# GpSimd writes the fake-quantised weights as bf16 integers itself; ScalarE no longer converts them

## The chip, the core and the metric

The kernel is one program on one core of a Trainium2 chip. The metric is the time of one execution on the device in microseconds (us). The engines of the core run their own instruction streams and meet at semaphores. The profile calls them PE (TensorE, matrix products and transposes through the array), DVE (VectorE), ACT (ScalarE), POOL (GpSimd) and SP (SyncE, which issues most DMAs). ACTq and SPq are DMA issues on those engines' queues.

## What is computed

A gated cross-attention block followed by a gated feed-forward block. The input is two sequences of 1024 rows of 256 values; the context has 64 rows for each. Cut to what matters:

```python
x = x + tanh(g_xattn) * xattn(layernorm(x), ctx, ctx, mask, Wq, bq, Wk, bk, Wv, bv, Wo, bo)   # 16 heads of 16
x = x + tanh(g_ffn)   * ffn(layernorm(x), ...)

def fake_quant_weight(w, bits=8):          # qmax = 127
    scale = max(abs(w)) / qmax
    return clip(round(w / scale), -qmax - 1, qmax) * scale

def qat_lora_linear(x, W, b, A, B):
    return x @ fake_quant_weight(W).T + b + 2.0 * (x @ A.T) @ B.T

h = gelu(qat_lora_linear(layernorm(x), W_fc, b_fc, A_fc, B_fc))     # 256 -> 1024
out = qat_lora_linear(h, W_proj, b_proj, A_proj, B_proj)            # 1024 -> 256
```

The two weight matrices of the feed-forward block are thus needed as integers between -128 and 127 (with their scale put on later), and transposed. They are quantised once, in the first chunk.

## The kernel before

The 2048 rows are worked on in four chunks of 512 (N = 512, T = 4 tiles of 128 rows); `c` is the chunk. Every engine has its program written out by hand, in its own function inside `flamingo_block`, and the order on each engine is the order of that code: no scheduler moves anything. An engine whose next instruction waits holds up all that is behind it. The eight PSUM banks are handed out in a fixed sequence (`bank_sequence`): PE claims a bank when its previous user has freed it, and signals `bank_full` when its result is there.

In the first chunk the quantising of the two weights is threaded between the attention's work:

- DVE finds the largest absolute value of each weight (lines 682 and 687), PE spreads it over the partitions (line 996), and DVE makes the reciprocal scale `wscale_inv` (line 698).
- POOL's `round_weights` works on each half of a weight, 128 partitions x 1024 values: line 335 multiplies by `wscale_inv` and adds `ROUNDER` (1.5 * 2^23, which rounds the value to an integer in fp32), line 337 clips with a minimum and a maximum. Both write fp32 in place, into `wfc_sb` or `wproj_sb`.
- ACT's `unround_wfc` (line 473) and `unround_wproj` (line 478) subtract `ROUNDER` from each half and write the integers as bf16 into `wfc_int` and `wproj_int`. These two have no memory of their own: `wfc_int` lies in the second half of `normed`, and `wproj_int` in the second half of `probsT`, and the profile names them so.
- PE transposes the integers half by half into PSUM: `transpose_wfc` (line 1006) and `transpose_wproj` (line 1027). ACT (lines 489 and 496) and, for the last half, DVE (line 767, `read_second_wprojT`) copy them into `wfcT` and `wprojT`.

`wproj_sb` also holds the input rows of chunks 2 and 3. SP issues their loads (line 258, 512 KB each) once both halves of `wproj_int` are written.

The work around the four conversions, in the order of the engines' code in chunk 0:

- ACT: ..., conversion of the first W_fc half, the logarithm and the inverse of the second softmax denominators (lines 444 and 448), conversion of the second W_fc half, copy of the first `wfcT` half (489), normalising of chunk 1's input (433), gating of a bias row (511), copy of the transposed input (409), and later the conversion of the first W_proj half, the copy of the first LoRA product (`t1`, line 632), the load of the GELU table (634), the conversion of the second W_proj half, and then GELU (527) and the high part of the hidden values (532), eight times.
- DVE beside the GELUs: the low part of hidden tile f (773), a row maximum of the next chunk's scores (727), and, after tile 0's, the copy of `wprojT` (767).
- POOL: both halves of W_fc; then the inverse deviations for chunk 1 (288, 292) and `mean_off` (301), for which ACT's normalising waits; then the second layer norm's deviations, both halves of W_proj, the split of a LoRA matrix, row additions (330), and `shift` (324) of the next chunk's scores.

Of the kernel before, what the change touches and what calls it, by code (L numbers as in the profile page):

```python
# [8 lines left out]
ALU = mybir.AluOpType  # L9
ACT = mybir.ActivationFunctionType  # L10
# [5 lines left out]
QMAX = 127.0  # L16

ROUNDER = 1.5 * 2.0**23
# [48 lines left out]
def flamingo_block(nc, x, ctx, mask, g_xattn, g_ffn, Wq, bq, Wk, bk, Wv, bv, Wo, bo,  # L67
# [5 lines left out]
    F = W_fc.shape[0]  # L73
# [5 lines left out]
    FC = F // P  # L79
# [15 lines left out]
    def nth(chunk, per_chunk, k=0):  # L95
        return chunk * per_chunk + (k + 1)

    with ExitStack() as stack:
# [3 lines left out]
        def sem(name):  # L102
            return stack.enter_context(nc.semaphore(name))
# [63 lines left out]
        wfc_int = normed[:, 1].rearrange("p t d -> p (t d)").bitcast(BF16).rearrange("p (f d) -> p f d", d=D)  # L167
        wproj_int = probsT[:, 1].rearrange("p j n -> p (j n)").bitcast(BF16)[:, 0:KD * F].rearrange("p (k f) -> p k f", f=F)
        wproj_halves = [wproj_sb[:, :, n * F // 2:(n + 1) * F // 2] for n in range(2)]
        wfc_halves = [wfc_sb[:, n * FC // 2:(n + 1) * FC // 2] for n in range(2)]  # L170
# [21 lines left out]
        wfc_max_ready, wproj_max_ready = sem("wfc_max_ready"), sem("wproj_max_ready")  # L192
        wmax_spread, wscale_ready = sem("wmax_spread"), sem("wscale_ready")
        lora_gain_ready = sem("lora_gain_ready")
        wfc_rounded, wfc_clipped, wfc_int_ready = (sem(f"wfc_{name}") for name in ("rounded", "clipped", "int_ready"))
        wproj_rounded, wproj_clipped, wproj_int_ready = (
            sem(f"wproj_{name}") for name in ("rounded", "clipped", "int_ready"))
        parts_high, parts_ready = sem("parts_high"), sem("parts_ready")
        aT_high, aT_ready = sem("aT_high"), sem("aT_ready")

# [66 lines left out]
        def _(pool):  # L267
# [62 lines left out]
                    nc.gpsimd.tensor_tensor(x_sb[c][:, tiles], x_sb[c][:, tiles],  # L330
                                            rows[:].unsqueeze(1).broadcast_to([P, 2, D]), ALU.add).then_inc(ready, 1)

            def round_weights(n, half, w, rounded, clipped):
                pool.wait_ge(wscale_ready, n + 1)
                nc.gpsimd.tensor_scalar(w, w, wscale_inv[:, n:n + 1], ROUNDER, ALU.mult, ALU.add).then_inc(rounded, 1)
                pool.wait_ge(rounded, half + 1)
                nc.gpsimd.tensor_scalar(w, w, ROUNDER + QMAX, ROUNDER - QMAX - 1, ALU.min, ALU.max).then_inc(clipped, 1)

            for pair in range(2):
                inverse_deviation(0, slice(2 * pair, 2 * pair + 2), pair + 1)  # L340
# [9 lines left out]
            for u in range(UNITS):  # L350
                shift(0, u)
            for half in range(2):
                round_weights(0, half, wfc_halves[half], wfc_rounded, wfc_clipped)
            inverse_deviation(0, slice(0, T), 3)
            mean_offsets(1)
            bfc_split()
# [1 line left out]
            for c in range(CHUNKS):  # L358
                if c == 1:
                    pool.wait_ge(normed_ready[0], nth(c, T, T - 1))  # L360
                    add_rows(c, bo_gated, x_bo_ready)
                if 0 < c < LAST:
                    inverse_deviation(0, slice(0, T), c + 3)
                    mean_offsets(c + 1)
                for pair in range(2):
                    inverse_deviation(1, slice(2 * pair, 2 * pair + 2), nth(c, 2, pair))
                if c == 0:
                    pool.wait_ge(normed_ready[1], T)
                    for half in range(2):
                        round_weights(1, half, wproj_halves[half], wproj_rounded, wproj_clipped)  # L370
                    bproj_split()
                    pool.wait_ge(rows_gated, 2)
                pool.wait_ge(normed_ready[1], nth(c, T, T - 1))
                add_rows(c, bproj_gated, x2_b_ready)
                if 0 < c < LAST:
                    pool.wait_ge(normed_ready[0], nth(c + 1, T, T - 1))
                    add_rows(c + 1, bo_gated, x_bo_ready)
                if c < LAST:
                    for u in range(UNITS):
                        shift(c + 1, u)  # L380

        @block.scalar
        def _(act):
# [84 lines left out]
                nc.scalar.activation(t2[:, (T - 1) * P:], bank("last_t2")[0:LR, P:2 * P], ACT.Copy)\  # L468
                    .then_inc(last_high_ready, 1)

            def unround_wfc(n):
                act.wait_ge(wfc_clipped, n + 1)
                nc.scalar.activation(wfc_int[:, n * FC // 2:(n + 1) * FC // 2], wfc_halves[n], ACT.Copy, bias=-ROUNDER)\
                    .then_inc(wfc_int_ready, 1)

            def unround_wproj(n):
                act.wait_ge(wproj_clipped, n + 1)
                nc.scalar.activation(wproj_int[:, :, n * F // 2:(n + 1) * F // 2], wproj_halves[n], ACT.Copy,
                                     bias=-ROUNDER).then_inc(wproj_int_ready, 1)

            def read_bfcT(n):
                key = ("bfcT", n)
                wait_full(act, key)
# [60 lines left out]
            def attention_first():  # L544
                exponentials(0, 0)
                exponentials(0, 1)
                place_values()
                exponentials(0, 2)
                exponentials(0, 3)
                exponentials(0, 4)  # L550
                exponentials(0, 5)
                log_denominators(0, 0)
                guess_inverse(0, 0)
                exponentials(0, 6)
                exponentials(0, 7)
                spread_a()
                unround_wfc(0)
                log_denominators(0, 1)
                guess_inverse(0, 1)
                unround_wfc(1)  # L560
                read_wfcT(0)
                normalise_input(1, range(T))
                gate_row(bproj_gated, 1)
                normed_transposed(1)
                read_wfcT(1)
                queries_out(1, 0)
# [43 lines left out]
            for c in range(CHUNKS):  # L610
                if c == 0:
                    attention_first()
                elif c < LAST:
                    attention_body(c)
                else:
                    attention_last(c)
                for k in range(KD):
                    key = ("x2T", c, k)
                    wait_full(act, key)
                    nc.scalar.activation(x2T_hi[:, k], bank(key), ACT.Copy).then_inc(x2hi_ready, 1)  # L620
                if c == 0:
                    read_bfcT(0)
                    read_bfcT(1)
                if c < LAST:
                    queries_out(c + 1, 1)
                if c == 0:
                    unround_wproj(0)
                key = ("lora1", c)
                wait_full(act, key)
                if c == 0:  # L630
                    act.wait_ge(lora_gain_ready, 1)
                nc.scalar.activation(t1[:], bank(key)[0:LR], ACT.Copy, scale=lora_gain[:, 0:1]).then_inc(t1hi_ready, 1)
                if c == 0:
                    act.preload_act_table(ACT.Gelu)
                    unround_wproj(1)
                for f in range(FC):
                    gelu(c, f)
                    hidden_high(c, f)
                    if c == 0 and f == 0:
                        read_first_wprojT()  # L640
                if c < LAST:
                    act.preload_act_table_set(EXP_AND_LN)
# [764 lines left out]
```

## Time and profile before

| | us |
|---|---|
| median of 3 runs | 185.97 |
| lowest and highest of them | 185.59 and 186.37 |
| the profiled execution, its own time | 185.64 |
| its span in the profile | 183.9 |

The profiled execution's time is 1.74 us longer than its span, which is what lies around the first and the last instruction seen. PE's granted clock was full in all 40 slices of the profile. The rows that matter are those of the timeline (which instruction starts when, and what released it) in two stretches of chunk 0: 25 to 36 us (W_fc) and 38 to 56 us (W_proj). An instruction that shows no idle time before it followed its engine's previous one; one with a bracket waited for the engine and line named.

### The profile page before, as it was taken

The page shows a single profiled execution, that of the slowest core. Times are in us where ns is not written, and L with a number is a line of the kernel's source. Part 1 is how long each engine was busy: PE and PEld are TensorE (multiplying, and loading weights), DVE is VectorE, ACT ScalarE, POOL GpSimd, SP SyncE. Part 2 cuts the span into 40 slices and gives each one's busy share as a digit, 9 for nine tenths or more (in the row PEclk, how much of TensorE's full clock was granted, in tenths as well). Part 3 has the DMA queues.
Part 4 walks back from the last instruction along what each step waited for, and adds up shares of the span by engine and source line. Part 5 has one row for each costly group of instructions (what it writes and reads, how often), then busy time and mean ns, then how long its engine had stood idle before and what let it go on. Part 6 is the DMA issues. An engine that isn't in the chain of part 4 may idle for free.

```text
span 183.9 us, 3416 instructions
## 1 busy us (share of the span) xinstructions
PE 174.2 (95%) x1255; PEld 132.4 (72%) x1255; DVE 132.2 (72%) x282; ACT 121.3 (66%) x218; POOL 80.9 (44%) x110
## 2 busy tenths in 40 slices
PE   6999889899989999999999999999999999899993
PEld 5677634657759938957789659768789369678992
DVE  2869999963899937765999578649995387735514
ACT  2362679878999868253998874456998821369740
POOL 3529888479551880373353800680718003500000
PEclk9999999999999999999999999999999999999999
DMA  5899100000510000010000001010000000000003
GB/s 174 233 333 328 29 0 5 2 0 2 182 49 0 0 4 28 29 32 29 2 0 4 0 0 59 1 57 0 5 0 0 0 30 31 30 29 4 0 0 114
DMA packets 10026, 8.38 MB, mean 46 GB/s; under 512 B 3181, under 2 KB 9738, under 8 KB 10010
## 3 DMA queue, kind: packets, MB, share of 16 engines
q1 hardware_dynamic: 9554, 8.03, 13.6%
q8 instruction: 10, 0.16, 0.4%
q10 hardware_dynamic: 456, 0.14, 0.4%
q14 instruction: 6, 0.05, 0.1%
HBM read 6.07 MB, written 2.10 MB: 44 GB/s over the span
## 4 chain that ended last, share of the span: by engine, by line
PE 71%; DVE 18%; DMA 4%; issue 2%; ACT 1%; SPq 1%; POOL 1%; DVEq 0%; POOLq 0%
PE ps L1144 17%; PE ps L1122 9%; PE ps L1126 8%; PE ps L1098 6%; PE ps L1072 6%; PE ps L945 5%; DMA wfc_sb<-in_L_ffn_W_fc 4%; PE ps L1135 4%; PE ps L1061 4%; PE ps L1081 3%; DVE shifted L721 3%; DVE row_max L727 3%; PE ps L936 2%; PE ps L1088 2%; PE ps L1112 2%
## 5 line engine op out<-in xcount | busy, mean ns | idle before, releaser
L324 POOL TENSOR_TENSOR shifted<-shifted,row_max 128x512 f32<-128x512 f32 x32 | 32.8, 1043 | 31.6 <-DVE row_max L727 31.3
L1144 PE MATMUL ps<-wprojT,h_hi 128*128 128x288 f32 x120 | 34.1, 309 | 0.0
L1144 PE MATMUL ps<-wprojT,h_lo 128*128 128x288 f32 x120 | 32.5, 295 | 0.0
L527 ACT ACTIVATE ps<-ps,bias_cols,wscale 128x512 f32<-128x512 f32 x32 | 23.8, 745 | 5.2 <-PE ps L1135 5.2
L773 DVE TENSOR_TENSOR h_lo<-ps,h_hi 128x512 fp32r<-128x512 f32 x32 | 22.1, 689 | 6.5 <-ACT h_hi L532 6.4
L1144 PEld LDWEIGHTS ps<-wprojT,h_hi 128*128 128x128 f32 x120 | 22.6, 189 | 0.3
L1144 PEld LDWEIGHTS ps<-wprojT,h_lo 128*128 128x128 f32 x120 | 22.6, 188 | 0.2
L439 ACT ACTIVATE probsT<-ps 128x512 f32<-128x512 f32 x32 | 17.9, 596 | 6.9 <-PE ps L1072 6.6
L1122 PE MATMUL ps<-x2T_hi,wfcT 128*128 128x512 f32 x64 | 20.7, 413 | 0.7 <-DVE h_lo L773 0.7
L721 DVE TENSOR_TENSOR shifted<-ps,mask_neg 128x512 f32<-128x512 f32 x32 | 20.6, 682 | 0.1
L727 DVE TENSOR_REDUCE row_max<-shifted 128x8 f32<-128x512 f32 x32 | 20.4, 677 | 0.0
L532 ACT ACTIVATE h_hi<-ps 128x512 fp32r<-128x512 f32 x32 | 19.1, 598 | 1.0
L1126 PE MATMUL ps<-x2T_lo,wfcT 128*128 128x512 f32 x64 | 19.8, 400 | 0.0
L1072 PE MATMUL ps<-ident,shifted 128*128 128x128 f32 x128 | 17.7, 277 | 1.3 <-ACT probsT L439 1.0
L1072 PEld LDWEIGHTS ps<-ident,shifted 128*128 128x128 f32 x128 | 14.1, 140 | 5.4 <-issue 2.9
L288 POOL TENSOR_TENSOR var_eps<-moments,epsilon 128x2 f32<-128x2 f32 (+1 forms) x13 | 2.5, 196 | 33.2 <-DVE moments L662 33.2
L1098 PE MATMUL ps<-wo_sb,oT 128*128 128x256 f32 x64 | 15.1, 384 | 0.4 <-DVE oT L739 0.4
L452 ACT ACTIVATE t_rows<-ps,lora_gain 128x128 f32<-128x128 f32 x15 | 5.5, 369 | 14.1 <-PE ps L1144 14.1
L1122 PEld LDWEIGHTS ps<-x2T_hi,wfcT 128*128 128x128 f32 x64 | 11.3, 188 | 4.8 <-DVE h_lo L773 1.1
L945 PE MATMUL ps<-xnT,wq_sb 128*128 128x512 f32 x28 | 13.4, 599 | 0.7 <-ACT xnT L409 0.7
L1126 PEld LDWEIGHTS ps<-x2T_lo,wfcT 128*128 128x128 f32 x64 | 11.8, 188 | 2.9
L1098 PEld LDWEIGHTS ps<-wo_sb,oT 128*128 128x128 f32 x64 | 11.7, 190 | 2.7 <-DVE oT L739 1.3
(158 smaller groups left out, 329.4 us busy)
## 6 DMA issues: line engine op xcount, KB each, us to landing
wfc_sb<-in_L_ffn_W_fc SPq DMA_DIRECT2D x2, 512.0 KB, 7.6
wproj_sb<-in_L_ffn_W_proj SPq DMA_DIRECT2D x1, 1024.0 KB, 8.8
wproj_sb<-in_x SPq DMA_DIRECT2D x2, 512.0 KB, 5.2
out<-x_front SPq DMA_DIRECT2D x8, 128.0 KB, 1.7
out<-wproj_sb SPq DMA_DIRECT2D x8, 128.0 KB, 1.7
x_front<-in_x SPq DMA_DIRECT2D x2, 256.0 KB, 3.5
x_front<-in_x SPq DMA_DIRECT2D x1, 512.0 KB, 7.2
wk_sb<-in_L_xattn_Wk SPq DMA_DIRECT2D x1, 256.0 KB, 4.1
```

Source lines behind the costliest of these rows:

```text
L324: nc.gpsimd.tensor_tensor(scores, scores, row_max[:, u].unsqueeze(2).broadcast_to([P, HH, KC]), ALU.subtract)\
L527: nc.scalar.activation(bank(key), bank(key), ACT.Gelu, bias=bfc_cols[:, f:f + 1], scale=wscale[:, 0:1])\
L532: nc.scalar.activation(h_hi[:, f], bank(("up", c, f)), ACT.Copy).then_inc(h_hi_ready, 1)
L721: nc.vector.tensor_tensor(shifted[:, u], bank(key).rearrange("p (t j k) -> p t j k", t=T, j=2), mask_neg[:, tiles].unsqueeze(2).broadcast_ ...
L727: nc.vector.tensor_reduce(row_max[:, u], shifted[:, u].rearrange("p t j k -> p (t j) k"), AX_X, ALU.max)\
L773: nc.vector.tensor_tensor(h_lo[:, f], bank(key), h_hi[:, f].bitcast(F32), ALU.subtract)\
L945: last = nc.tensor.matmul(dst, wq_sb[:, k, m * P:(m + 1) * P], xnT[:, k], start=(k == 0), stop=(k == KD - 1))
L1072: last = nc.tensor.transpose(dst[:, t * P:(t + 1) * P], shifted[:, u, t].rearrange("p j k -> p (j k)"), ident[:])
L1098: last = nc.tensor.matmul(dst[:, t % 2 * D:(t % 2 + 1) * D], oT[:, m, t * P:(t + 1) * P], wo_sb[:, m], start=(m == 0 and t % 2 == 0), stop ...
L1122: nc.tensor.matmul(dst, wfcT[:, k, f * P:(f + 1) * P], x2T_hi[:, k], start=(k == 0), stop=False)
L1126: nc.tensor.matmul(bank(("up", c, f)), wfcT[:, k, f * P:(f + 1) * P], x2T_lo[:, k], start=False, stop=False)
L1144: last = nc.tensor.matmul(dst[:, 0:DOWN], h[:, f, t * P:(t + 1) * P], wprojT[:, f], start=(f == 0 and n == 0), stop=(f == FC - 1 and n == ...
```

## The change

POOL's second operation keeps the minimum, and in place of the maximum adds `-ROUNDER`; its output is the bf16 integer tile itself. (With a scale taken from the largest absolute value, no rounded value lies below -127.) ACT's two functions and their four calls are gone, and with them the semaphores between POOL and ACT; POOL's second operation signals `wfc_int_ready` and `wproj_int_ready`, for which PE and SP wait.

```diff
+            def round_weights(n, half, w, integers, rounded, ready):
                 pool.wait_ge(wscale_ready, n + 1)
                 nc.gpsimd.tensor_scalar(w, w, wscale_inv[:, n:n + 1], ROUNDER, ALU.mult, ALU.add).then_inc(rounded, 1)
                 pool.wait_ge(rounded, half + 1)
-                nc.gpsimd.tensor_scalar(w, w, ROUNDER + QMAX, ROUNDER - QMAX - 1, ALU.min, ALU.max).then_inc(clipped, 1)
+                nc.gpsimd.tensor_scalar(integers, w, ROUNDER + QMAX, -ROUNDER, ALU.min, ALU.add).then_inc(ready, 1)
...
             for half in range(2):
-                round_weights(0, half, wfc_halves[half], wfc_rounded, wfc_clipped)
+                round_weights(0, half, wfc_halves[half], wfc_int[:, half * FC // 2:(half + 1) * FC // 2],
+                              wfc_rounded, wfc_int_ready)
...
-                        round_weights(1, half, wproj_halves[half], wproj_rounded, wproj_clipped)
+                        round_weights(1, half, wproj_halves[half],
+                                      wproj_int[:, :, half * F // 2:(half + 1) * F // 2], wproj_rounded, wproj_int_ready)
...
-            def unround_wfc(n):
-                act.wait_ge(wfc_clipped, n + 1)
-                nc.scalar.activation(wfc_int[:, n * FC // 2:(n + 1) * FC // 2], wfc_halves[n], ACT.Copy, bias=-ROUNDER)\
-                    .then_inc(wfc_int_ready, 1)
-
-            def unround_wproj(n):
-                act.wait_ge(wproj_clipped, n + 1)
-                nc.scalar.activation(wproj_int[:, :, n * F // 2:(n + 1) * F // 2], wproj_halves[n], ACT.Copy,
-                                     bias=-ROUNDER).then_inc(wproj_int_ready, 1)
...
-                unround_wfc(0)
                 log_denominators(0, 1)
                 guess_inverse(0, 1)
-                unround_wfc(1)
...
-                if c == 0:
-                    unround_wproj(0)
...
                     act.preload_act_table(ACT.Gelu)
-                    unround_wproj(1)
```

No instruction changes its place among the others on any engine: POOL has as many as before, ACT four fewer. On ACT, in chunk 0 from the last query copy to the second GELU (bank_fullN is the signal that PE has filled bank N; wproj_clipped is POOL's), before:

```order
L420 ACTIVATE qT<-ps,bias_cols 128x512 [waits bank_full3]
L478 ACTIVATE probsT<-wproj_sb 128x2x512 [waits wproj_clipped]
L632 ACTIVATE t<-ps,lora_gain 128x512 [waits lora_gain_ready,bank_full5]
L634 ACT_TABLE_LOAD
L478 ACTIVATE probsT<-wproj_sb 128x2x512 [waits wproj_clipped]
L527 ACTIVATE ps<-ps,bias_cols,wscale 128x512 [waits bank_full7]
L532 ACTIVATE h_hi<-ps 128x512 [waits hidden_ready]
L496 ACTIVATE wprojT<-ps 128x4x256 [waits bank_full0]
L527 ACTIVATE ps<-ps,bias_cols,wscale 128x512 [waits bank_full4]
```

and the same place now, with the changed kernel's line numbers:

```order
L422 ACTIVATE qT<-ps,bias_cols 128x512 [waits bank_full3]
L620 ACTIVATE t<-ps,lora_gain 128x512 [waits lora_gain_ready,bank_full5]
L622 ACT_TABLE_LOAD
L519 ACTIVATE ps<-ps,bias_cols,wscale 128x512 [waits bank_full7]
L524 ACTIVATE h_hi<-ps 128x512 [waits hidden_ready]
L488 ACTIVATE wprojT<-ps 128x4x256 [waits bank_full0]
L519 ACTIVATE ps<-ps,bias_cols,wscale 128x512 [waits bank_full4]
```

Only the two L478 rows are gone; the first GELU now stands right behind the table load.

## Rows read from the trace of the kernel before

**Rows 1.** The page: busy time by engine; the chain's shares by engine.

```profile
PE 174.2 (95%) x1255; PEld 132.4 (72%) x1255; DVE 132.2 (72%) x282; ACT 121.3 (66%) x218; POOL 80.9 (44%) x110
...
PE 71%; DVE 18%; DMA 4%; issue 2%; ACT 1%; SPq 1%; POOL 1%; DVEq 0%; POOLq 0%
```

**Rows 2.** Timeline, 25-36 us: start, duration, engine, line, operation [idle before <-releaser].

```profile
27.29 1.06 PE L1081 MATMUL ps<-probsT,pair_ones 128*32 128x512 f32 x8 [0.74 <-ACT probsT L439]
...
27.48 1.09 ACT L473 ACTIVATE normed<-wfc_sb 128x1024 bf16<-128x1024 f32 x1
...
28.43 0.64 ACT L444 ACTIVATE den_ln<-ps 128x512 f32<-128x512 f32 x1
...
28.68 1.04 POOL L337 TENSOR_SCALAR wfc_sb<-wfc_sb 128x1024 f32<-128x1024 f32 x1
...
29.65 0.62 PE L1006 MATMUL ps<-ident_bf,normed 128*128 128x128 bf16 x8
29.68 0.38 DVE L662 BATCH_NORM_AGGREGATE moments<-stats 128x2 f32<-128x6 f32 x4
29.75 1.06 ACT L473 ACTIVATE normed<-wfc_sb 128x1024 bf16<-128x1024 f32 x1
29.98 0.67 DVE L733 TENSOR_TENSOR ps<-ps,den_guess 128x512 f32<-128x512 f32 x1
...
30.15 0.20 POOL L288 TENSOR_TENSOR var_eps<-moments,epsilon 128x4 f32<-128x4 f32 x1 [0.42 <-DVE moments L662]
...
32.01 2.08 ACT L433 ACTIVATE normed<-x_front,mean_off,rstd 128x256 f32<-128x256 f32 x4 [0.29 <-POOL mean_off L301]
...
33.93 0.61 PE L1006 MATMUL ps<-ident_bf,normed 128*128 128x128 bf16 x8
...
35.34 1.09 ACT L409 ACTIVATE xnT<-ps 128x512 f32<-128x512 f32 x2 [0.86 <-PE ps L936]
```

**Rows 3.** Timeline, 42-46 us, the same columns.

```profile
42.50 1.04 POOL L337 TENSOR_SCALAR wproj_sb<-wproj_sb 128x1024 f32<-128x1024 f32 x1
42.55 1.04 ACT L478 ACTIVATE probsT<-wproj_sb 128x1024 bf16<-128x1024 f32 x1
...
43.80 0.69 ACT L632 ACTIVATE t<-ps,lora_gain 128x512 fp32r<-128x512 f32 x1 [0.21 <-PE ps L1112]
...
44.51 1.28 ACT L634 ACT_TABLE_LOAD   x1
...
45.80 1.06 ACT L478 ACTIVATE probsT<-wproj_sb 128x1024 bf16<-128x1024 f32 x1
45.84 0.39 PE L1135 MATMUL ps<-t,bfcT 128*128 128x512 f32 x1
```

**Rows 4.** Timeline, 46-53 us, the same columns.

```profile
46.77 0.73 ACT L527 ACTIVATE ps<-ps,bias_cols,wscale 128x512 f32<-128x512 f32 x1
46.89 0.92 SPq L258 DMA_DIRECT2D wproj_sb<-in_x  x2
...
48.17 0.69 DVE L773 TENSOR_TENSOR h_lo<-ps,h_hi 128x512 fp32r<-128x512 f32 x1 [0.37 <-ACT h_hi L532]
...
49.15 0.62 PE L1027 MATMUL ps<-ident_bf,probsT 128*128 128x128 bf16 x8
...
49.80 1.23 DVE L767 CAST wprojT<-ps 128x1024 fp32r<-128x1024 bf16 x1 [0.35 <-PE ps L1027]
...
51.68 0.74 PE L1122 MATMUL ps<-x2T_hi,wfcT 128*128 128x512 f32 x2 [0.70 <-DVE h_lo L773]
```

**Rows 5.** Timeline of ACT: the seventh GELU of chunk 0.

```profile
55.62 0.75 ACT L527 ACTIVATE ps<-ps,bias_cols,wscale 128x512 f32<-128x512 f32 x1 [0.22 <-PE ps L1135]
```

**Rows 6.** POOL's operations by line: busy us, mean ns | idle before.

```profile
L308 POOL TENSOR_TENSOR bfc_parts<-bfc_lora,bfc_parts 128x512 fp32r<-128x512 f32 x1 | 1.3, 1267 | 0.1
L342 POOL TENSOR_SCALAR ctx_twice<-ctxT 128x512 f32<-128x512 f32 x1 | 0.6, 622 | 0.0
...
L279 POOL CAST ident_bf<-ident 128x128 bf16<-128x128 f32 x1 | 0.3, 289 | 0.1
```

More of the change, by code:

```diff
@@ L194, in flamingo_block @@
         lora_gain_ready = sem("lora_gain_ready")
-        wfc_rounded, wfc_clipped, wfc_int_ready = (sem(f"wfc_{name}") for name in ("rounded", "clipped", "int_ready"))
-        wproj_rounded, wproj_clipped, wproj_int_ready = (
-            sem(f"wproj_{name}") for name in ("rounded", "clipped", "int_ready"))
+        wfc_rounded, wfc_int_ready = sem("wfc_rounded"), sem("wfc_int_ready")
+        wproj_rounded, wproj_int_ready = sem("wproj_rounded"), sem("wproj_int_ready")
         parts_high, parts_ready = sem("parts_high"), sem("parts_ready")
@@ L331, in add_rows @@
                                             rows[:].unsqueeze(1).broadcast_to([P, 2, D]), ALU.add).then_inc(ready, 1)
-            def round_weights(n, half, w, rounded, clipped):
+            def round_weights(n, half, w, integers, rounded, ready):
                 pool.wait_ge(wscale_ready, n + 1)
```

## The prediction

> **What bounds the kernel now.** I read the page's busy shares and the chain of work that ended last first. PE is busy 95% of the span and carries 71% of the chain; DVE carries 18%, ACT and POOL 1% each although ACT is busy for 66% [rows 1]. So ACT's busy time by itself pays nothing: each removed conversion has to be followed, in the timeline, to the next instruction that waits for PE, DVE or POOL, and the question at each is what comes last there. The reader should look at two stretches of chunk 0 only, 25 to 36 us and 38 to 56 us, since the conversions run once. All numbers below are of the profiled execution (185.64 us: a span of 183.9 and 1.74 around it); the median of the three runs, 185.97, is 0.33 above it, and I add that at the end.
>
> **What is removed.** Four ACT instructions: 1.09, 1.06, 1.04 and 1.06 us [rows 2, 3], 4.25 us of ACT. One after the other:
>
> First W_fc half (27.48 to 28.57). Next on ACT is the logarithm of the denominators, which starts at 28.43. It needs PE's denominators, which end at 27.29 + 1.06 = 28.35 [rows 2]. Without the conversion ACT would be idle and start it 0.08 after that, at 28.43 again. Gain 0. Even if it came earlier, the one who waits for its result is DVE, which starts its next softmax step (L733) at 29.98 straight after its own moments (L662, 29.68 + 0.38) with no idle time [rows 2]. PE wants the integers of this half at 29.65 and does not wait for them.
>
> Second W_fc half (29.75 to 30.81). Behind it is the copy of the first transposed half, which waits for PE's transposes (29.65 + 0.62 = 30.27 [rows 2]) and could start some 0.4 us earlier. Then ACT must normalise chunk 1's input at 32.01, and there it already idles 0.29 us for POOL's mean_off [rows 2]. POOL in turn waited 0.42 us for DVE's moments before it began that at 30.15 [rows 2]. DVE's moments are not touched, so ACT idles about 0.7 instead of 0.29 and the normalising stays at 32.01. PE transposes this half's integers at 33.93; they were ready at 30.81 and will be at 29.72 (28.68 + 1.04), both long before. Gain 0.
>
> First W_proj half (42.55 to 43.59). Behind it, the copy of the LoRA product starts at 43.80 after 0.21 us of idle time for PE [rows 3]. ACT idles 1.1 us more. Gain 0.
>
> Second W_proj half (45.80 to 46.86). This is the only one that holds something up. ACT's first GELU starts at 46.77 without idle time [rows 4], while PE's last product for its bank starts at 45.84 and takes 0.39 [rows 3]. So the GELU can start near 46.3, 0.45 us earlier; bounds are 0.2, if the signal took 0.3 longer than that, and 0.5, without any delay behind the product. Follow it: the high part, then DVE's low part at 48.17, which had idled 0.37 for ACT [rows 4]. DVE can use just that 0.37, since before it lie its own mask additions; it then makes its row maximum and reaches its copy of wprojT. That copy starts at 49.80 after idling 0.35 for PE's transposes of the second half, 49.15 + 0.62 = 49.77 [rows 4]. PE had no idle time before those transposes, and their integers had been ready since 46.86. So DVE now idles 0.35 + 0.37 = 0.72 and the copy starts at 49.80 again. What bounds the stretch comes right behind it: PE's next up-projection at 51.68 waits 0.70 us for DVE's second low part, which stands behind that copy [rows 4]. That one keeps its time. On ACT the lead lasts until the seventh GELU, which waits for PE at 55.62 anyway (0.22 idle) [rows 5]. Gain 0; what is late next is PE's transposes at 49.15.
>
> **What is added.** POOL's four second operations change their second step (add in place of maximum) and write 2 bytes instead of 4. The trace has no such instruction. From above, a fast side: being shorter than 1.04 us brings nothing, since POOL waits for DVE behind the W_fc halves (0.42) and PE doesn't wait for either. The nearest rows: the existing form takes 1.04 us for 1024 values [rows 2]; a multiply and add of 512 takes 0.622 [rows 6], which is the same line (0.418 for 512 more values, about 0.2 fixed), so the kind of arithmetic costs nothing; and POOL's one fp32-to-bf16 instruction, 128 values in 0.289 [rows 6], lies on it too (0.2 + 128 x 0.82 ns = 0.31). I take 1.04, so 0 added. The far end is the slowest rate per value that POOL shows, 1.267 us for 512 with two inputs [rows 6], 2.53 us for 1024, or x = 1.49 more for each operation.
>
> What x costs: both W_fc halves come in a row, so POOL ends 2x later. It had 0.42 idle, less 0.08 from one instruction to the next, so mean_off is late by 2x - 0.34. ACT idled 0.86 for PE behind its normalising and the gating of a row [rows 2], and what it copies next, PE needs for chunk 1's queries. So the end moves by 2x - 0.34 - 0.86 = 2x - 1.2 at most (I find no later slack that is sure): nothing up to x = 0.60, and 1.8 us at x = 1.49. Both W_proj halves have over 5 us until PE wants them (43.54 against 49.15 for the second [rows 3, 4]).
>
> A row against a rule: the rows show 0.82 ns a value for every one-input operation of POOL, in fp32. The Trainium skill, "GPSIMD Engine Reference", section 3.1, says that a loop body of up to two operations runs at the port's rate of 1.03 cycles a value, and a longer one is bound by issue slots, 1.8 cycles at best. If the narrowing made the body longer, its 1.8 cycles would be, as an estimate from that page, 1.5 us plus the fixed part for 1024 values, an x of 0.7: 0.2 us by the formula above, which no measurement here would tell from 0. The bf16 row above speaks for the first rate.
>
> **What is moved.** The signal to SP comes from POOL at 43.54 (42.50 + 1.04) rather than from ACT at 46.86, behind which SP issued at 46.89 [rows 3, 4], so the loads of chunks 2 and 3 (1 MB) start 3.3 us earlier. Their data is not wanted before DVE's statistics in chunk 1, beyond 60 us, so it brings nothing. They now run beside ACT's table load at 44.51 [rows 3] and POOL's row additions. No row shows what that does; the bounds I take are 0 and a table load twice as long, 1.28 us more on ACT. Of these the 1.06 of the conversion that stood behind it and the 0.37 and 0.35 that DVE idled are free, so even that would cost nothing. I take 0. POOL's place in its own order is unchanged, and no new wait stands before anything: ACT loses four waits.
>
> **Sum:** 0 (W_fc halves) + 0 (first W_proj half) + 0 (second; 0.45 won and lost again at 49.80) + 0 (POOL) + 0 (loads) = 0. Span 183.9, run 185.6, median 186.0.
>
> **The rivals.**
> 1. The early GELU does reach PE. If DVE's order let the second low part come earlier, PE's 0.70 us wait at 51.68 would shrink by the 0.45 won: 186.0 - 0.45 = 185.5, at most 185.3. Against it: the copy at 49.80 was released by PE, not by ACT [rows 4]. Chance 0.08, and within 0.5%.
> 2. ACT's whole 4.25 us counts, because the chain's shares hide short waits of which each conversion ended one: 186.0 - 4.25 = 181.7. Against it are the idle times on ACT behind three of the four. Parts of it, from 1 us on, are in this case too. Chance 0.06.
> 3. Slower: POOL's narrow write runs at the slowest rate of its rows, 2.53 us. mean_off, ACT's normalising, PE's transposes and the queries of chunk 1 come late by 1.8 us: 186.0 + 1.8 = 187.8. It decides from x = 0.60 on, and passes 0.5% (0.93 us) at x = 1.07, an operation of 2.1 us. For it: no row has this form and size. Against it: both near rows. Chance 0.09.
> 4. The change doesn't do what it says, as the integers would be needed only where ACT's were: the order on POOL and ACT says that it does, and for the integers to be late for PE at 29.65, where ACT's conversion of them began at 27.48 already, POOL's operation would have to be 2.1 us longer than now. No chance of its own; it is the far end of 3.
>
> **How the numbers follow.** No change: 0.77. Rival 1: 0.08. Rival 2: 0.06. Rival 3: 0.09. A measurement of this kernel tells about 0.5% from no change, 0.93 us. Within it are the forecast and rival 1, 0.85; faster 0.06; slower 0.09. The predicted time is that of the likeliest, 186.0. The range goes from 184.9 (a spread of the runs of 0.4 to either side, and rival 1's 0.70 below that) to 187.8, the end of rival 3; beyond it lies most of rival 2.
>
> **What would show it.** In the profile after: POOL's second operation near 1.04 us with bf16 output (much above 1.6 would make me wrong on the slow side); ACT's idle before line 433's successor near 0.7 and its start still near 32.0; the first GELU near 46.3; DVE idle some 0.7 before its copy of wprojT, which still starts near 49.8; PE still waiting some 0.7 for the low part near 51.7; SP's two loads issued near 43.6. If the copy starts clearly before 49.8, or PE's wait at 51.7 has shrunk, rival 1 or 2 holds, and if mean_off comes after 33 us, rival 3.

## The result, and the profile after

| | before | after |
|---|---|---|
| median, us | 185.86 (4 runs) | 191.69 (4 runs) |
| lowest and highest | 185.59 to 186.37 | 190.87 to 192.15 |
| the profiled execution | 185.64 | 190.87 |
| its span | 183.9 | 189.1 |

The ratio is 1.0306, with a 95% interval from 1.0262 to 1.0349: the changed kernel is slower by 3%, 5.8 us. The forecast was 186.0, and its range ended at 187.8.

POOL's groups by line in the profile after (busy us, mean ns of one | idle before):

```profile
L337 POOL TENSOR_SCALAR normed<-wfc_sb 128x1024 bf16<-128x1024 f32 x2 | 7.3, 3634 | 0.2
L337 POOL TENSOR_SCALAR probsT<-wproj_sb 128x1024 bf16<-128x1024 f32 x2 | 7.3, 3631 | 0.2
```

The second operation takes 3.63 us where it took 1.04 [rows 2]. That is beyond the slowest end that the prediction gave it, 2.53.

The timeline after, for the stretch that answers to [rows 2] (start, duration, engine, line, operation [idle before <-releaser]; the changed kernel's lines 287, 300, 411, 435, 923, 932, 993, 1002 are 288, 301, 409, 433, 936, 945, 1006, 1015 of before):

```profile
25.29 1.13 POOL L335 TENSOR_SCALAR wfc_sb<-wfc_sb,wscale_inv 128x1024 f32<-128x1024 f32 x1 [0.73 <-DVE wscale_inv L685]
26.50 3.64 POOL L337 TENSOR_SCALAR normed<-wfc_sb 128x1024 bf16<-128x1024 f32 x1
...
31.33 3.63 POOL L337 TENSOR_SCALAR normed<-wfc_sb 128x1024 bf16<-128x1024 f32 x1
34.93 0.20 POOL L287 TENSOR_TENSOR var_eps<-moments,epsilon 128x4 f32<-128x4 f32 x1
35.01 0.62 PE L993 MATMUL ps<-ident_bf,normed 128*128 128x128 bf16 x8 [0.66 <-POOL normed L337]
...
36.80 2.08 ACT L435 ACTIVATE normed<-x_front,mean_off,rstd 128x256 f32<-128x256 f32 x4 [4.89 <-POOL mean_off L300]
37.45 1.91 PE L923 MATMUL ps<-ident,normed 128*128 128x128 f32 x8 [1.82 <-ACT normed L435]
...
39.29 1.08 ACT L411 ACTIVATE xnT<-ps 128x512 f32<-128x512 f32 x2
...
40.03 3.60 PE L932 MATMUL ps<-xnT,wq_sb 128*128 128x512 f32 x4 [0.67 <-ACT xnT L411]
...
43.47 1.04 PE L923 MATMUL ps<-ident,normed 128*128 128x128 f32 x8
44.35 1.04 PE L1002 MATMUL ps<-ident,bfc_parts 128*128 128x128 f32 x8
```

and of the kernel before, the rows that answer to these and that the earlier rows do not hold:

```profile
25.14 1.13 POOL L335 TENSOR_SCALAR wfc_sb<-wfc_sb,wscale_inv 128x1024 f32<-128x1024 f32 x1 [0.73 <-DVE wscale_inv L698]
...
36.09 1.96 PE L945 MATMUL ps<-xnT,wq_sb 128*128 128x512 f32 x4 [0.67 <-ACT xnT L409]
...
37.88 1.45 PE L936 MATMUL ps<-ident,normed 128*128 128x128 f32 x8
...
39.16 1.04 PE L1015 MATMUL ps<-ident,bfc_parts 128*128 128x128 f32 x8
```

Read it as a chain. POOL begins the inverse deviations at 34.93 instead of 30.15 [rows 2], 4.78 us late (0.15 of that was there before the change had any effect: L335 starts at 25.29 against 25.14), and no longer waits for DVE there. ACT, with nothing else to do, idles 4.89 us for `mean_off` and starts its normalising at 36.80 instead of 32.01 [rows 2]. Its next copy starts at 39.29 instead of 35.34, 3.95 late: the 0.86 us that it used to idle have been used up. PE starts chunk 1's queries 3.94 us late. Up to here this is the path of rival 3. The integers themselves are late too: PE takes up the second W_fc half at 35.01, after a wait of 0.66 us for it, where it had done so at 33.93 without one [rows 2]; but then it still has 1.82 us to wait for ACT.

The next row was in no case of the prediction: the four query products take 3.60 us (the same group took 1.96 from 36.09 before). Stretches of 1 us in the profile after, with the columns: busy us of PE, PEld, DVE, ACT and POOL (instructions), then the granted clock, DMA share and GB/s:

```profile
36.00:37.00 1.00, 0.00 (x0) 0.00 (x0) 0.96 (x6) 0.20 (x1) 0.92 (x4) 1.00 0.07 16
37.00:38.00 1.00, 0.49 (x3) 0.26 (x4) 0.00 (x1) 1.00 (x3) 0.92 (x2) 1.00 0.00 0
38.00:39.00 1.00, 0.89 (x5) 0.42 (x6) 0.00 (x0) 1.00 (x3) 0.92 (x3) 1.00 0.00 0
39.00:40.00 1.00, 0.36 (x2) 0.12 (x2) 0.32 (x1) 0.98 (x3) 0.92 (x3) 0.97 0.00 0
40.00:41.00 1.00, 0.97 (x1) 0.50 (x2) 0.73 (x3) 1.00 (x2) 0.64 (x1) 0.50 0.00 0
41.00:42.00 1.00, 1.00 (x3) 0.46 (x2) 0.54 (x3) 0.30 (x1) 0.48 (x1) 0.50 0.00 0
42.00:43.00 1.00, 1.00 (x3) 0.44 (x2) 0.00 (x0) 0.00 (x0) 0.92 (x2) 0.50 0.00 0
43.00:44.00 1.00, 1.00 (x6) 0.53 (x5) 0.00 (x0) 0.33 (x1) 1.00 (x1) 0.82 0.00 0
```

After its thin stretch from 35.5 to 40 us, TensorE's granted clock is 0.50, the 1.2 GHz level, and the query products run at it until 43.6. The Trainium skill's page "TensorE: Matmul & The Clock Gate", Part 1, says that the gate halves the clock of an array that has been idle; this trace agrees in that the fall follows a stretch with waits of 0.66 and 1.82 us, but the array was not idle all through it: it had 0.62 and 1.91 us of transposes there.

Then 43.47 stands against about 37.88, and the group after it, which took 1.45 us before since half of it waited for DVE, takes 1.04. At 44.35 the shift has its final size, 5.19 us against 39.16 before, and it stays: the spans differ by 5.2. So in this execution: 3.94 us of delay (with the 0.15 from ahead of L335), 1.64 of half clock, 0.4 given back.

The stretch of W_proj, later by those 5.2 us, looks as predicted on ACT, DVE and PE:

```profile
51.44 0.75 ACT L519 ACTIVATE ps<-ps,bias_cols,wscale 128x512 f32<-128x512 f32 x1 [0.47 <-PE ps L1122]
...
54.97 1.23 DVE L754 CAST wprojT<-ps 128x1024 fp32r<-128x1024 bf16 x1 [0.81 <-PE ps L1014]
...
56.85 0.73 PE L1109 MATMUL ps<-x2T_hi,wfcT 128*128 128x512 f32 x2 [0.70 <-DVE h_lo L760]
```

The first GELU now waits for PE (0.47), the copy of `wprojT` is still released by PE, with DVE idling 0.81 us before it instead of 0.35, and PE still waits 0.70 us [rows 4].

### The profile page after: what moved, and what is told of

Its sections match the earlier page's. It is cut to its first block, busy times and chain, and to the rows that moved or that the text cites. A ratio compares the mean times of both kernels' runs of the same rounds, so it can differ in the third digit from the quotient of the medians.

```text
span 189.1 us, 3412 instructions
## 1 busy us (share of the span) xinstructions
PE 176.1 (93%) x1255; PEld 132.8 (70%) x1255; DVE 132.1 (70%) x282; ACT 117.7 (62%) x214; POOL 91.2 (48%) x110
## 4 chain that ended last, share of the span: by engine, by line
PE 71%; DVE 12%; POOL 6%; DMA 4%; ACT 3%; issue 2%; SPq 1%; DVEq 0%; ACTq 0%
PE ps L1131 16%; PE ps L1109 8%; PE ps L1113 8%; PE ps L932 6%; PE ps L1085 6%; PE ps L1059 6%; DMA wfc_sb<-in_L_ffn_W_fc 4%; POOL normed L337 4%; PE ps L1122 4%; PE ps L1048 3%; PE ps L1068 3%; DVE shifted L708 3%; DVE row_max L714 3%; PE ps L923 2%; PE ps L1075 2%; PE ps L1099 2%
## 5 line engine op out<-in xcount | busy, mean ns | idle before, releaser
L323 POOL TENSOR_TENSOR shifted<-shifted,row_max 128x512 f32<-128x512 f32 x32 | 32.8, 1044 | 29.4 <-DVE row_max L714 29.1
L932 PE MATMUL ps<-xnT,wq_sb 128*128 128x512 f32 x28 | 15.0, 663 | 0.7 <-ACT xnT L411 0.7
```

The lines of the kernel that those rows point to most:

```text
L323: nc.gpsimd.tensor_tensor(scores, scores, row_max[:, u].unsqueeze(2).broadcast_to([P, HH, KC]), ALU.subtract)\
L932: last = nc.tensor.matmul(dst, wq_sb[:, k, m * P:(m + 1) * P], xnT[:, k], start=(k == 0), stop=(k == KD - 1))
```

## The experiments

**Theory and rivals.** Two questions: why the operation takes 3.63 us, and how its extra 2.6 us become 5.8. For the first, theory A puts it down to the pair of steps (minimum, then add), theory B to the bf16 output. Executions reach POOL's first operation on W_fc (L335) at different times, between 24.98 us (e2) and 27.82 us (e8), which moves all that follows; where two traces are compared below, times are counted from the start of that operation. Counted so, the end of the span comes at 158.8 us in the kernel before and at 163.8 in the changed one.

### Which half of the operation is slow: e1, e2, e3, e9

e1, multiply and add, to bf16:

```diff
-                nc.gpsimd.tensor_scalar(integers, w, ROUNDER + QMAX, -ROUNDER, ALU.min, ALU.add).then_inc(ready, 1)
+                nc.gpsimd.tensor_scalar(integers, w, 1.0, -ROUNDER, ALU.mult, ALU.add).then_inc(ready, 1)
```

> The changed kernel with one edit: the second operation multiplies by 1.0 and adds -ROUNDER (no minimum), still writing bf16. Theory A (the pair minimum-then-add has no fast form on POOL, the output type is free): the operation takes about 1.04 us, as multiply-and-add of 512 values takes 0.622, and the kernel comes to the time before, 185.9 us, since ACT's four conversions bought nothing. Theory B (a bf16 output is what makes a two-step operation slow): 3.6 us an operation and 191.7 us.

e2, minimum and add in fp32, in the kernel before:

```diff
-                nc.gpsimd.tensor_scalar(w, w, ROUNDER + QMAX, ROUNDER - QMAX - 1, ALU.min, ALU.max).then_inc(clipped, 1)
+                nc.gpsimd.tensor_scalar(w, w, ROUNDER + QMAX, -ROUNDER, ALU.min, ALU.add).then_inc(clipped, 1)
...
-                nc.scalar.activation(wfc_int[:, n * FC // 2:(n + 1) * FC // 2], wfc_halves[n], ACT.Copy, bias=-ROUNDER)\
+                nc.scalar.activation(wfc_int[:, n * FC // 2:(n + 1) * FC // 2], wfc_halves[n], ACT.Copy)\
```

> The kernel before with one edit: POOL's second operation is minimum-then-add of -ROUNDER, still fp32 in place, and ACT converts without subtracting. Theory A (the pair): 3.6 us an operation, and the kernel comes to 191.5 to 193 us, since ACT's conversion of the first W_fc half now also comes 1 us too late for PE. Theory B (the bf16 output): 1.04 us and 185.9 us.

e3 is the changed kernel with `ROUNDER + QMAX, ROUNDER - QMAX - 1, ALU.min, ALU.max` to bf16.

> The changed kernel with the old pair minimum-then-maximum, writing bf16; the constant is not subtracted, so this leaves out a part of the computation. Theory A (the pair): 1.04 us an operation and 185.9 us. Theory B (the bf16 output): 3.6 us and 191.7 us. If both are needed together, this one, e1 and e2 are all fast.

e9 has `-ROUNDER, QMAX, ALU.add, ALU.min`.

> The changed kernel with the same two steps in the other order: add -ROUNDER first, then the minimum with 127, writing bf16. Theory A in the form that the mix of an arithmetic step and a comparison is what is slow: 3.6 us and 191.7 us. Theory A in the form that only the order minimum-then-add is: 1.04 us and 185.9 us. Theory B: 3.6 us.

| | steps -> output | mean ns of one | kernel, us | ratio to before |
|---|---|---|---|---|
| before | min, max -> fp32 | 1040 | 186.17 (beside e1, e2, e3, e9) | |
| e3 | min, max -> bf16 | 1040 | 187.08 (one run) | |
| e1 | mult, add -> bf16 | 1044 | 186.64 | 1.0030 [0.9993, 1.0066] |
| e2 | min, add -> fp32 | 3634 | 191.53 | 1.0285 [1.0242, 1.0327] |
| after | min, add -> bf16 | 3634 | 191.69 | 1.0306 [1.0262, 1.0349] |
| e9 | add, min -> bf16 | 3639 | 191.95 (one run) | |

The first four rows of the table settle B: the output type changes nothing. POOL's groups of e2 and of e1:

```profile
L337 POOL TENSOR_SCALAR wfc_sb<-wfc_sb 128x1024 f32<-128x1024 f32 x2 | 7.3, 3634 | 0.2
```

```profile
L337 POOL TENSOR_SCALAR normed<-wfc_sb 128x1024 bf16<-128x1024 f32 x2 | 2.1, 1044 | 0.2
```

e1 says a second thing. It is the change that the prediction had costed, with the operation at 1.04 us and no ACT conversions, and it can't be told from the kernel before: the interval of the ratio holds 1, and the profiled span ends 158.7 us after L335, against 158.8 before. From e1's timeline:

```profile
26.98 1.12 POOL L335 TENSOR_SCALAR wfc_sb<-wfc_sb,wscale_inv 128x1024 f32<-128x1024 f32 x1 [0.73 <-DVE wscale_inv L685]
...
33.85 2.08 ACT L435 ACTIVATE normed<-x_front,mean_off,rstd 128x256 f32<-128x256 f32 x4 [0.68 <-POOL mean_off L300]
...
45.28 0.92 SPq L257 DMA_DIRECT2D wproj_sb<-in_x  x2
...
48.11 0.75 ACT L519 ACTIVATE ps<-ps,bias_cols,wscale 128x512 f32<-128x512 f32 x1 [0.47 <-PE ps L1122]
...
51.65 1.23 DVE L754 CAST wprojT<-ps 128x1024 fp32r<-128x1024 bf16 x1 [0.81 <-PE ps L1014]
...
53.52 0.73 PE L1109 MATMUL ps<-x2T_hi,wfcT 128*128 128x512 f32 x2 [0.70 <-DVE h_lo L760]
```

L335 starts at 26.98 in e1 and at 25.14 before. So the copy of `wprojT` comes 24.67 us after it, against 24.66 before, while the first GELU comes at 21.13 against 21.63: the 0.5 us are won on ACT and end at that copy.

### Which forms are fast: e10, e14, e15

Each of these is e1 with a different form in each of the four places, for instance (e10):

```diff
+                a, b, first, second = ((-ROUNDER, 1.0, ALU.add, ALU.mult), (-ROUNDER, None, ALU.add, None),
+                                       (ROUNDER, -QMAX - 1, ALU.subtract, ALU.max),
+                                       (ROUNDER, 0.0, ALU.subtract, ALU.add))[2 * n + half]
```

> e1 with another form in each of the four places, in order of time: W_fc's halves add-then-multiply by 1.0 and add alone, W_proj's halves subtract-then-maximum with -128 and subtract-then-add of 0.0. All write bf16. Theory A (a mix of arithmetic and comparison is slow, everything else fast): about 1.04, 1.04, 3.6, 1.04 us, and 186.0 to 186.5 us. Rival (only the pairs seen so far, multiply-add and minimum-maximum, have a fast form): 3.6 us for every pair, and 191 us.

> Four further pairs in the four places of e1, in order of time: add-then-add, multiply-then-subtract, multiply-then-minimum, maximum-then-minimum, all to bf16 (the last two don't subtract the constant, so W_proj's integers are not right and that part of the computation is left out). Theory C (a table of fast pairs, made of multiply with add in either order and minimum with maximum): 3.6, 3.6, 3.6 us and 1.04 us. Rival D (a subtraction, or a comparison with arithmetic, is slow, all other pairs fast): 1.04, 3.6, 3.6, 1.04 us.

> Four more forms in the same places: subtract-then-multiply, multiply alone, minimum alone, multiply-then-multiply, all to bf16 (values are left wrong in the last three, which leave out subtracting the constant). Theory C: 3.6, 2.8, 2.8, 3.6 us, as add alone took 2.80. Rival D: 3.6 us for the first, 2.8 or less for the two single steps, 1.04 us for the last.

The timeline of POOL in e10 (L341 is the single step, L343 a pair):

```profile
26.65 1.05 POOL L343 TENSOR_SCALAR normed<-wfc_sb 128x1024 bf16<-128x1024 f32 x1
...
28.88 2.80 POOL L341 TENSOR_SCALAR normed<-wfc_sb 128x1024 bf16<-128x1024 f32 x1
...
40.47 3.65 POOL L343 TENSOR_SCALAR probsT<-wproj_sb 128x1024 bf16<-128x1024 f32 x1
...
45.31 3.64 POOL L343 TENSOR_SCALAR probsT<-wproj_sb 128x1024 bf16<-128x1024 f32 x1
```

and in e15 (L342 is a single step, L344 a pair):

```profile
27.03 3.66 POOL L344 TENSOR_SCALAR normed<-wfc_sb 128x1024 bf16<-128x1024 f32 x1
...
31.87 2.78 POOL L342 TENSOR_SCALAR normed<-wfc_sb 128x1024 bf16<-128x1024 f32 x1
...
42.41 2.79 POOL L342 TENSOR_SCALAR probsT<-wproj_sb 128x1024 bf16<-128x1024 f32 x1
...
46.39 1.05 POOL L344 TENSOR_SCALAR probsT<-wproj_sb 128x1024 bf16<-128x1024 f32 x1
```

All forms over 128 x 1024 fp32 values, with constants as operands, each form tried with one choice of constants:

| about 1.05 us | about 2.8 us | about 3.65 us |
|---|---|---|
| mult-add, add-mult, mult-mult, min-max | add, mult, min alone | min-add, add-min, subtract-add, subtract-max, subtract-mult, mult-subtract, add-add, mult-min, max-min |

e10 took 185.99 us, e14 190.56 and e15 190.6, one run each; e14 and e15 have slow operations on W_fc, e10 only the single addition.

Neither theory for e10 survived, and C and D missed in part too. A mix of arithmetic and comparison is slow, but so are subtract-add and add-add, without any comparison. C had four of its five slow forms and mistook mult-mult for a fifth; D took add-add for fast. Maximum-minimum, which both had as fast, is slow while minimum-maximum is fast: the order counts. What remains is a list: four pairs are fast, and all else is slow, a single step too, which takes less than a slow pair and 2.7 times a fast one. That POOL has fast code for a few pairs and a general path for the rest fits it; no run looks inside, so that stays a reading.

### Where the slow operation costs: e4, e5

e4 makes the change for W_proj alone, e5 for W_fc alone:

```diff
-                        round_weights(1, half, wproj_halves[half], wproj_rounded, wproj_clipped)
+                        round_to_bf16(1, half, wproj_halves[half],
+                                      wproj_int[:, :, half * F // 2:(half + 1) * F // 2], wproj_rounded, wproj_int_ready)
```

> The change made for W_proj alone; W_fc is clipped in fp32 by POOL and converted by ACT as before. The operation is slow here too (3.63 us, twice). Theory: a slow operation costs only where its 2 x 2.6 us outrun the slack; W_proj's second half would be ready at about 43.5 + 5.2 = 48.7 us where PE asks for it at 49.15, so 185.9 to 186.4 us. Rival: POOL's extra busy time counts wherever it lies, half of it here: 188.8 us.

> The change made for W_fc alone; W_proj as before. Theory: all of the loss comes from here, by way of mean_off, which is 4.8 us late: 191.5 us, with TensorE's clock falling near 40 us as in the changed kernel. Rival (half the loss each): 188.8 us.

e4: 185.92 us, ratio 1.0006 [0.9986, 1.0027]. e5: 191.93 us, 1.0320 [1.0291, 1.0350]. The same two slow operations cost nothing that can be told in one place and everything in the other. In e4's timeline the second half is ready just before PE takes it up, without a wait:

```profile
45.22 3.63 POOL L343 TENSOR_SCALAR probsT<-wproj_sb 128x1024 bf16<-128x1024 f32 x1
...
49.40 0.62 PE L1031 MATMUL ps<-ident_bf,probsT 128*128 128x128 bf16 x8
```

45.22 + 3.63 = 48.85 against 49.40. e10 adds a point on the side of W_fc: there its two halves were 0.01 and 1.76 us longer than 1.04, and PE took up chunk 1's second query products at 40.35, which is 0.31 later than before where L335 was 0.30 later. So 1.77 us more on POOL costs nothing, where the prediction's formula gave 1.77 - 1.2 = 0.57. Chunk 1's first query products are 0.39 us late there (36.78 against 36.09, less the 0.30), and what follows makes that up, as PE had waited for DVE there before.

### What the clock cost: e8, e13

e8 puts 15 products whose results are overwritten into the three places where PE waits, e13 only 6:

```diff
+                fill("xT", 1)
                 transpose_wfc(1)
+                fill("xT", 4)
                 transpose_normed("xT", 0, 1, range(T))
+                fill("q", 1)
                 queries(1, 0)
```

> The changed kernel, with 15 extra matrix products on TensorE (ident x wo_sb, 256 columns, results overwritten) in the places where it waits in vain: 3 before the transposes of W_fc's second half, 9 before those of the next input, 3 before the queries. Nothing is taken out. Theory: the four query products took 3.6 us instead of 1.7 because TensorE's clock fell after its idle time, so with the engine busy they take 1.7 to 2 us and the kernel loses the 1.9 us: 189.6 to 190.1 us. Rival: the lower clock has another cause; then the products make it as slow as the changed kernel or a little slower, 191.7 to 192.2 us.

> The changed kernel with 6 filling products instead of 15, at 0.43 us each: 1 before the transposes of W_fc's second half (a wait of 0.66 us), 4 before those of the next input (1.82 us), 1 before the queries (0.67 us). Theory (the clock fell after the idle time, and its fall costs up to 1.9 us): the four query products take 1.7 to 2.0 us, and the kernel 189.7 to 190.3 us. Rival (the clock's fall costs no time on the path that sets the end): 191.5 to 192 us, whatever the query products take.

e8 came to 192.9 us, ratio 1.033 [1.027, 1.039]. Its clock was 1.00 all through these stretches and its query products took 1.88 us, as the theory has it, but I had taken a filling product for half of what it costs. The nine before the transposes took 4.10 us, twice the wait:

```profile
38.64 4.10 PE L1154 MATMUL ps<-wo_sb,ident 128*128 128x256 f32 x18
...
42.58 1.04 PE L923 MATMUL ps<-ident,normed 128*128 128x128 f32 x8
```

So the kernel's time alone decides nothing. The trace does:

```profile
27.82 1.12 POOL L335 TENSOR_SCALAR wfc_sb<-wfc_sb,wscale_inv 128x1024 f32<-128x1024 f32 x1 [1.30 <-DVE wscale_inv L685]
...
44.75 1.88 PE L932 MATMUL ps<-xnT,wq_sb 128*128 128x512 f32 x4
```

Counted from L335, the query products start 2.19 us later than in the changed kernel (16.93 against 14.74), and the end comes only some 0.5 later (164.3 against 163.8). The 1.7 us between the two are the 3.60 - 1.88 = 1.72 that the products are shorter.

e13 shows it on the kernel's time: 189.44 us, ratio 1.0187 [1.0171, 1.0204], with the POOL operation as slow as ever. Its timeline and its windows (the columns as above):

```profile
25.64 1.13 POOL L335 TENSOR_SCALAR wfc_sb<-wfc_sb,wscale_inv 128x1024 f32<-128x1024 f32 x1 [0.72 <-DVE wscale_inv L685]
...
37.16 2.08 ACT L435 ACTIVATE normed<-x_front,mean_off,rstd 128x256 f32<-128x256 f32 x4 [4.90 <-POOL mean_off L300]
...
40.40 1.96 PE L932 MATMUL ps<-xnT,wq_sb 128*128 128x512 f32 x4 [0.23 <-ACT xnT L411]
```

```profile
36.00:41.00 5.00, 4.56 (x20) 2.68 (x20) 2.06 (x9) 3.81 (x8) 4.68 (x9) 1.00 0.00 0
41.00:45.00 4.00, 4.00 (x23) 2.75 (x22) 2.07 (x5) 3.19 (x6) 3.04 (x3) 1.00 0.00 0
```

The engine has more to do and the kernel is 2.25 us faster than the changed one (191.69 - 189.44). In the traces the query products start at the same time, 14.76 and 14.74 us after L335, and the end comes 1.5 us earlier (162.3 against 163.8), about what the products are shorter, 3.60 - 1.96 = 1.64. So the clock costs 1.5 to 1.7 us in the profiled execution and 2.2 by the medians. The late `mean_off` is the rest: 3.5 us by the traces (162.3 against 158.8), 3.6 to 3.8 by the medians (e13 stands 3.78 above the kernel before of its own chip, 185.66).

The fall does not last equally long each time. Between 36 and 45 us the granted clock falls to 0.50 in every trace with a slow pair on W_fc and no filling (the changed kernel, e2, e5, e9, e14, e15), for 3 to 7 us, and in none of the others. In e5 and e9 it was at 0.50 from 38 us on, ahead of the third wait. The changed kernel's three other executions had mean clocks of 0.978 to 0.982, against 0.991 in the profiled one; and e5 and e9, whose traces have 0.982, end 164.1 and 164.7 us after L335, against 163.8. A longer fall would thus explain why the medians give the clock more; it is not shown for those three. One thing speaks against taking 2.2 us for its price everywhere: three of e2's four executions had mean clocks of 0.998 to 1.000 and still took 191.0 to 192.1 us, where the profiled one, with 0.991, took 190.6. They have no traces, so what they lost instead stays open.

### Can the freed ACT be used: e6, e7, e11, e12

The chain at 49.80 says what stood in ACT's way: DVE's copy of `wprojT`. e6 (on e1) and e7 (on the kernel before) move it behind the low part of hidden tile 1:

```diff
                 for f in range(FC):
                     hidden_low(c, f)
+                    if c == 0 and f == 1:
+                        read_second_wprojT()
...
-                    if c == 0 and f == 0:
-                        read_second_wprojT()
```

> e1 (multiply and add, bf16 output, no ACT conversions) with DVE's copy of the second half of wprojT moved behind the low part of hidden tile 1. PE's 0.70 us wait for that low part, which stood behind the copy, should go: the ACT that has no conversion left has tile 1's high part ready some 0.5 us earlier. Expected 0.5 to 0.7 us below e1: 185.5 to 185.9 us against e1's 186.3 or so. If the copy was not what held PE, no change.

> The kernel before with the same move of DVE's copy and nothing else. ACT's fourth conversion still stands before the first GELU, so tile 1's high part ends at 50.32 and its low part near 51.0, where PE asks at 50.98: the wait shrinks from 0.70 to about 0.1 us, 185.4 us. If ACT's lead is worth something once the copy is out of the way, e6 beats this one by 0.1 us or so, which these rounds would not tell apart.

e6: 186.08 us, 1.0019 [0.9999, 1.0039]; e7: 186.04, 1.0027 [1.0007, 1.0047]. No gain, and neither the 0.5 to 0.7 us expected of e6 nor the 0.4 or so of e7. The wait had moved; PE's list of waits in e7 shows it before other transposes:

```profile
PE ps L1072 <- DVE h_lo L773: 0.6, 1, 0.6
```

The copy now pushed DVE's later tiles back, up to the last low part, for whose bank PE waited near 59.5 us. e11 and e12 therefore also put the mask additions of scores tiles 6 and 7 behind the low part of hidden tile 7:

```diff
+                    elif c == 0 and f >= 6:
+                        if f == 7:
+                            mask_scores(1, 6)
+                            mask_scores(1, 7)
                     elif c < LAST:
                         mask_scores(c + 1, f)
```

> e6 with one more move: on DVE in chunk 0 the low part of hidden tile 7 comes before the mask addition of scores tile 6. In e6 TensorE's 0.70 us wait had gone from the up-projection and come back as 0.57 us before its transposes near 60.7 us, for the low part of tile 7. With that 0.6 us earlier the gain should stay: 0.5 to 0.6 us below the kernel before, 185.2 to 185.4 us. Rival: it comes back a third time, at the row maxima and shifts of the next chunk, which are now later by nothing but their slack: 185.8 us.

> The kernel before with the same two moves. In its variant with one move TensorE waited 0.57 us near 59.5 us as in e6, so ACT's freed time was worth nothing there. If it is still worth nothing, this kernel comes to the time of e11 within 0.1 us; if ACT's four conversions hold something once DVE is out of the way, it is 0.2 to 0.4 us behind e11.

e11: 185.42 us against 186.30 of the kernel before, measured beside it, ratio 0.9963 [0.9933, 0.9994]. e12: 185.95 us, 0.9983 [0.9956, 1.0009]. The wait for a low part is gone from PE's list in both. The profiled spans are 183.3 (e11), 183.9 (e12) and 183.9 (before). e11 is the fastest of all, by 0.4%, with an interval that just leaves out no change; it is less than the 0.5% from which the prediction takes a difference as told. e12's interval includes no change, and it lies 0.5 us behind e11 by the medians of 12 runs each, whose ranges (184.94 to 186.92, and 185.21 to 186.82) overlap. Counted from L335 the spans end at 158.1 us (e11), 158.6 (e12), 158.7 (e6) and 159.2 (e7), so with the freed ACT the end comes 0.5 us earlier in either pair, by one trace of each. That the freed ACT is what e11 has over e12 is likely and not shown.

## Why the prediction was wrong

**What failed.** One term of the sum: "I take 1.04, so 0 added", and with it the bound, "the far end is ... 2.53 us for 1024". The operation takes 3.63. The step behind it was that "the kind of arithmetic costs nothing", drawn from two rows, minimum-maximum and multiply-add [rows 2, 6]. Both are among the four fast pairs; the trace held no slow one that worked on 128 x 1024 values. ("Every one-input operation" at 0.82 ns a value was not quite so either: line 335, with a factor for each partition, takes 1.13 us.) e2 alone, with the old output type, would have shown that the pair is what counts. I had looked for the danger in the new output type, for which the rows were right: 1.044 us in e1. And I had closed the range with the slowest rate of another kind of operation, where nothing in the trace tied a new pair to any row.

**The rival.** Rival 3 has the path right, link by link, from `mean_off` by ACT's normalising and PE's transposes to chunk 1's queries, though it named the narrow write as the cause and gave it 0.09. Its formula, 2x - 1.2, gives 3.98 at the measured x = 2.59; the path without the clock's share was 3.79 in the queries' start (3.94 less the 0.15 from ahead of L335) and 3.4 behind the wait for DVE that it swallowed. The 0.4 that I had not dared to count as slack was there. e10 shows the same on the small side: 1.77 us in all cost nothing. Rival 4's condition came true as well, an operation more than 2.1 us longer than now, and PE had the first W_fc half 0.44 us late (30.24 - 25.29 against 29.65 - 25.14), which came to nothing before the next wait.

**What was missing in every case.** That a wait of PE has a second price. PE idled 0.66, 1.82 and 0.67 us in a row (the last of these it had before too) and then ran its next products at half the clock; e13 puts that at 2.2 us by the medians, and its trace at 1.5. With the formula less 0.4 and this, the right x would give 186.0 + 3.6 + 2.2 = 191.8 by the medians, or 191.1 with the trace's share; 191.69 was measured. Both corrections are read from the results, so this sum accounts for the time and forecasts nothing.

**What held.** All four conversions of ACT were worth nothing that can be told: e1, at 1.003 [0.9993, 1.0066], is that sum measured. The logarithm still starts behind PE's denominators; the first GELU comes 0.5 us earlier (0.45 forecast) and the copy of `wprojT` on the same tick; PE's 0.70 us wait stays. The earlier loads of chunks 2 and 3 (45.28 in e1) did no harm that can be seen, the table load included. W_proj's slack of "over 5 us" was right and nearly all used: e4 spends 5.2 us of it and arrives 0.55 before PE. Rival 1 was wrong as priced: with the copy out of the way (e6) the gain did not reach the kernel's time either, but met the next wait, and after a second move (e11) some of it may have come out.

**The rule from the Trainium skill.** The Trainium skill, "GPSIMD Engine Reference", section 3.1, names 1.8 cycles a value as the best case of a longer loop body. The slow pairs take (3.63 - 0.2) / 1024 = 3.35 ns a value, 4.0 cycles at that section's 1.2 GHz, four times the fast ones' 0.82 ns; taking the best case for an estimate was as wrong as the rows that I trusted.

## What to carry to other kernels

On GpSimd a new pair of steps is a new operation: its price can't be read off another pair, and a form that does the same with a pair already seen in the trace (here multiply by 1.0 and add) is the safe choice; it leaves out the minimum, which this scale does not need. Before giving an engine off the critical path more work, find the small results that stand behind it in its queue (here `mean_off`, 128 x 4 values) and count their slack, since the same 5.2 us cost nothing in one place (e4) and some 6 us in another (e5). And where a wait of TensorE grows, price the clock too, not only the wait.

## What the runs showed of the hardware that was not expected

- GpSimd's operations with one or two constants over 128 x 1024 fp32 values, in the forms tried, come in three speeds: 1.04 to 1.05 us (multiply-add, add-multiply, multiply-multiply, minimum-maximum), 2.8 us (a single step) and 3.63 to 3.66 us (nine other pairs, maximum-minimum among them). Doing less can take longer: adding alone takes 2.80 us, adding and multiplying by 1.0 takes 1.05.
- Writing bf16 instead of fp32 changes neither of the two pairs tried with both (minimum-maximum 1040 and 1040 ns; minimum-add 3634 and 3634 ns; the other forms were measured with bf16 output alone).
- Waits of 0.66 and 1.82 us, followed by one of 0.67, within 5 us, with thin work between them, brought the granted clock from 1.00 to 0.50 for some 3.6 us; six filling products of some 0.45 us each (one, four and one in the three waits) kept it at 1.00 and made the kernel 2.25 us faster by the medians, 1.5 us by the traces.
